# Scores of an mLSTM block: one 32-row matmul per head instead of a block-diagonal operand

## The edit

Each head gets a matmul of its own: 32 rows of kT against the same 32 rows of qT, 128 columns out. `q_blk`, its memset, its four DMAs per batch and their semaphores go. The scores of a whole row block t (eight heads, 1024 columns) lie in one two-bank tile, heads 2m and 2m+1 in different banks; they are issued in two halves of four heads, between the exponents. VectorE multiplies a row block at once, so there are two products of 1024 columns per batch instead of four of 512. Product 0 stands where product 0 stood, product 1 where product 3 stood, behind `log_forget`. The scores of block 1 wait for product 0 of the same batch, those of block 0 for product 1 of the batch before.

```diff
-        q_blk = sb("q_blk", [P, SLOTS, HPG, HG * T * P])
-        qk_ps = [pb("qk_ps0", [P, HPG, P]), pb("qk_ps1", [P, HPG, P])]
+        qk_ps = pb("qk_ps", [P, 2, HG * 2, P])
...
-            def q_blocks(b):
...
-                    for h in range(HPG):
-                        rows = slice(DH * h, DH * (h + 1))
-                        sp.dma_start(q_blk[rows, b.n0 % SLOTS, h],
-                                     qT[rows, b.n0 % SLOTS].rearrange("p g t i -> p (g t i)"))\
-                          .then_inc(blk_loaded[b.n0 % SLOTS], 16)
...
-            pool.memset(q_blk[:, :, :, :], 0.0).then_inc(preset, 1)
...
-            def product(b, i):
-                if b.exists():
-                    dve.wait_ge(masked[i], b.count())
-                    dve.wait_ge(qk_made[i], b.count())
+            def product(b, t):
+                if b.exists():
+                    for n in range(HG):
+                        dve.wait_ge(masked[t * HG + n], b.count())
+                    dve.wait_ge(qk_made[t], b.count())
                     wait(dve, cv_made, b + -1)
-                    dve.tensor_tensor(c_sb[:, i], d_sb[:, i], qk_ps[i % 2][:, :, :], ALU.mult)\
-                       .then_inc(c_done[i], 1)
+                    c, d = (x[:, t * HG:(t + 1) * HG].rearrange("p n (m j) s -> p (n m) j s", j=2) for x in (c_sb, d_sb))
+                    dve.tensor_tensor(c, d, qk_ps[:, :, :, :].rearrange("p j m s -> p m j s"), ALU.mult)\
+                       .then_inc(c_done[t], 1)
...
             def step(k):                                  # VectorE
-                product(k + -1, 2)
                 log_forget(k + 1)
-                product(k + -1, 3)
+                product(k + -1, 1)
                 z_absmax(k + -3)
...
-                product(k, 1)
                 gate_one(k + 2)
...
-            def scores(b, i):
...
+            def scores(b, t, half):
+                if b.exists():
+                    if half == 0:
+                        if t == 0:
+                            pe.wait_ge(kT_kept, b.count())
+                            pe.wait_ge(qT_kept, b.count())
+                            wait(pe, c_done[1], b + -1)
+                        else:
+                            pe.wait_ge(c_done[0], b.count())
                     else:
-                        pe.wait_ge(c_done[i - 2], b.count())
-                    cols = slice((n * T + t) * P, (n * T + t + 1) * P)
-                    pe.matmul(qk_ps[i % 2][:, :, :], kT[:, b.n0 % SLOTS, n, t, :], q_blk[:, b.n0 % SLOTS, :, cols],
-                              start=True, stop=True).then_inc(qk_made[i], 1)
+                        pe.wait_ge(qk_half[t], b.count())
+                    for n in range(HG):
+                        for j in range(2):
+                            h = 2 * half + j
+                            rows = slice(DH * h, DH * (h + 1))
+                            last = pe.matmul(qk_ps[:, j, n * 2 + half, :], kT[rows, b.n0 % SLOTS, n, t, :],
+                                             qT[rows, b.n0 % SLOTS, n, t, :], start=True, stop=True,
+                                             skip_group_check=True)
+                    last.then_inc(qk_made[t] if half else qk_half[t], 1)
...
             def step(k):                                  # TensorE
-                scores(k, 3)
                 columns_k(k + 4)
...
                 exponent(k + 1, 0)
                 z_columns(k + -2)
-                scores(k + 1, 0)
+                scores(k + 1, 0, 0)
                 exponent(k + 1, 1)
-                scores(k + 1, 1)
+                scores(k + 1, 0, 1)
                 linear(k + -2)
                 exponent(k + 1, 2)
                 decay_columns(k + 2)
-                scores(k + 1, 2)
+                scores(k + 1, 1, 0)
                 exponent(k + 1, 3)
+                scores(k + 1, 1, 1)
```

More of the change, by code:

```diff
@@ L190, in flamingo_program @@
         stored = [sem(f"stored{n}") for n in range(SLOTS)]
-        blk_loaded = [sem(f"blk_loaded{n}") for n in range(SLOTS)]
         arg_loaded = [[sem(f"arg{p}_loaded{n}") for n in range(2)] for p in range(PARTS)]
@@ L199, in flamingo_program @@
         cv_made = sem("cv_made")
-        arg_made, exp_done, masked, qk_made, c_done = (
-            [sem(f"{n}{i}") for i in range(4)]
-            for n in ("arg_made", "exp_done", "masked", "qk_made", "c_done"))
+        arg_made, exp_done, masked = (
+            [sem(f"{n}{i}") for i in range(4)] for n in ("arg_made", "exp_done", "masked"))
+        qk_half, qk_made, c_done = ([sem(f"{n}{t}") for t in range(T)] for n in ("qk_half", "qk_made", "c_done"))
         u_kept, ub_made, sq_done, ss_done = (sem(n) for n in ("u_kept", "ub_made", "sq_done", "ss_done"))
@@ L398, in step @@
                 load_ctx(k + 5)
-                q_blocks(k + 3)
                 exponent_operands(k + 2, 0)
@@ L551, in keep_kT @@
                     act.wait_ge(kT_made, g.count())
-                    wait(act, qk_made[3], g + -4)
+                    wait(act, qk_made[1], g + -4)
                     wait(act, pre_made, pair_of(g + -4))
@@ L559, in keep_qT @@
                     act.wait_ge(qT_made, g.count())
+                    wait(act, qk_made[1], g + -4)
                     wait(act, pre_made, pair_of(g + -4))
-                    wait_dma(act, blk_loaded, g + -4, copies=HPG)
                     act.activation(qT[:, g.n0 % SLOTS].rearrange("p g t i -> p (g t i)"), misc[g.n0 % 2][:, :],
@@ L598, in exponentials @@
                     act.wait_ge(arg_made[i], b.count())
-                    wait(act, c_done[i], b + -1)
+                    wait(act, c_done[i // HG], b + -1)
                     act.activation(d_sb[:, i], arg_ps[:, :, :], ACT.Exp).then_inc(exp_done[i], 1)
@@ L1178, in exponent @@
                       .then_inc(arg_made[i], 1)
-            def scores(b, i):
+            def scores(b, t, half):
                 if b.exists():
[L1182 to L1187, removed]
-                    else:
-                        pe.wait_ge(c_done[i - 2], b.count())
-                    cols = slice((n * T + t) * P, (n * T + t + 1) * P)
-                    pe.matmul(qk_ps[i % 2][:, :, :], kT[:, b.n0 % SLOTS, n, t, :], q_blk[:, b.n0 % SLOTS, :, cols],
-                              start=True, stop=True).then_inc(qk_made[i], 1)
+                    if half == 0:
[5 more added lines that the diff above has]
+                            pe.wait_ge(c_done[0], b.count())
+                    else:
+                        pe.wait_ge(qk_half[t], b.count())
[7 more added lines that the diff above has]
+                    last.then_inc(qk_made[t] if half else qk_half[t], 1)
             def weighted_values(b):
@@ L1204, in weighted_values @@
                         t, n = divmod(i, HG)
-                        pe.wait_ge(c_done[i], b.count())
+                        pe.wait_ge(c_done[t], b.count())
                         for h in range(HPG):
```

## What the kernel has to compute

```python
# 32 batches, S = 256 rows, E = 256 columns, 8 heads of 32; everything in fp32
log_D = jnp.where(mask, fg_mat + igate[..., None, :], -jnp.inf)
D = jnp.exp(log_D - max(log_D))
qk = einsum('bhsd,bhtd->bhst', q, k / sqrt(32))      # q = layernorm(x), k = v = ctx
C = qk * D
C_norm = C / (maximum(abs(sum(C)), exp(-max_log_D)) + EPS)
h = einsum('bhst,bhtd->bhsd', C_norm, v)
x = x + tanh(g) * multihead_layernorm(h, weight)
x = x + tanh(g2) * int8_linear(layernorm(x), rhs)
```

## The kernel as it stood

| | |
|---|---|
| time, median of 3 (lowest, highest) | 500.12 us (496.69, 503.78) |
| span of the profiled execution | 501.2 us |
| TensorE matmul, busy | 396.0 us (79%) |
| TensorE weight loads, busy | 245.4 us (49%) |
| VectorE busy | 419.2 us (84%) |
| ScalarE busy | 323.3 us (65%) |
| GpSimd busy | 304.9 us (61%) |
| chain that ended last | VectorE 33%, TensorE 26%, issue 24% |

### Its profile

One profiled execution on the slowest core, in us unless ns is written; L12 is line 12 of the kernel. 1 busy time (PEld: TensorE's weight loads), 2 busy tenths in 40 slices (PEclk: granted clock), 3 DMA queues, 4 the chain that ended last, 5 costly groups with the idle time before them and its releaser, 6 DMA issues.

```text
span 501.2 us, 11770 instructions
## 1 busy us (share of the span) xinstructions
PE 396.0 (79%) x2988; PEld 245.4 (49%) x2988; DVE 419.2 (84%) x1169; ACT 323.3 (65%) x851; POOL 304.9 (61%) x392
## 2 busy tenths in 40 slices
PE   1609798888878797988988798887878797988822
PEld 1405465555535463655555465554535464654410
DVE  2414859998899999998998998799999999899983
ACT  4515557766767686766767676676767686656532
POOL 8015547566685757566684666567685667676642
PEclk9999989988999899888899898899999899889965
DMA  6733222315224233315133233314334132311111
GB/s 163 209 115 89 87 88 86 110 47 150 62 75 140 65 106 107 106 45 150 60 101 111 67 106 107 106 42 128 85 93 122 45 99 73 86 44 44 44 63 42
DMA packets 47163, 45.99 MB, mean 92 GB/s; under 512 B 7768, under 2 KB 42684, under 8 KB 46908
## 3 DMA queue, kind: packets, MB, share of 16 engines
q1 hardware_dynamic: 47136, 45.69, 31.3%
HBM read 28.11 MB, written 8.39 MB: 73 GB/s over the span
## 4 chain that ended last, share of the span: by engine, by line
DVE 33%; PE 26%; issue 24%; POOL 4%; DMA 4%; ACT 4%; SPq 3%; DVEq 2%; POOLq 0%; ACTq 0%
DVE c_sb L881 9%; PE ub_ps L1238 5%; PE qk_ps L1191 5%; PE misc L1274 4%; DMA x_in<-x 4%; DVE lin L1062 3%; DVE n_eps L977 3%; PE misc L1222 2%; DVE n_inv L990 2%; PE u_ps L1208 2%; DVE lf L929 2%; DVE z_scale L1036 2%; DVEq L261 2%; DVE z_amax L1030 1%; PE arg_ps L1176 1%
## 5 line engine op out<-in xcount | busy, mean ns | idle before, releaser
L1191 PE MATMUL qk_ps<-q_blk,kT 128*128 128x512 f32 x256 | 142.2, 637 | 21.9 <-DVE c_sb L881 21.9
L455 POOL TENSOR_SCALAR_AFFINE_SELECT d_sb<-d_sb 128x256 f32<-128x256 f32 x128 | 54.1, 423 | 98.2 <-ACT d_sb L600 98.0
L881 DVE TENSOR_TENSOR c_sb<-d_sb,qk_ps 128x512 f32<-128x512 f32 x128 | 84.3, 668 | 2.3 <-issue 1.3
L600 ACT ACTIVATE d_sb<-arg_ps 128x512 f32<-128x512 f32 x128 | 75.7, 592 | 13.3 <-PE arg_ps L1176 13.2
L1208 PE MATMUL u_ps<-c_sb,v_row 128*32 128x128 f32 x1024 | 45.3, 284 | 27.2 <-DVE c_sb L881 26.4
L1191 PEld LDWEIGHTS qk_ps<-q_blk,kT 128*128 128x128 f32 x256 | 44.5, 197 | 41.1 <-DVE c_sb L881 34.8
L512 POOL TENSOR_TENSOR y<-y,w_head 128x512 f32<-128x512 f32 x32 | 40.8, 1275 | 19.5 <-DVE y L1021 19.4
L1176 PE MATMUL arg_ps<-arg_rhs,arg_lhs 114*128 114x512 bf16 x128 | 50.0, 391 | 0.1
L423 POOL TENSOR_TENSOR res<-res,lin 128x512 f32<-128x512 f32 x32 | 40.8, 1274 | 9.1 <-DVE lin L1062 9.1
L467 POOL TENSOR_SCALAR parts<-a_m 16x512 bf16<-16x512 f32 x16 | 9.7, 608 | 59.7 <-issue 34.3
L1208 PEld LDWEIGHTS u_ps<-c_sb,v_row 128*32 128x32 f32 x1024 | 23.2, 110 | 44.8 <-DVE c_sb L881 39.8
(11 more groups left out here) (116 smaller groups left out, 982.3 us busy)
## 6 DMA issues: line engine op xcount, KB each, us to landing
x_in<-x SPq DMA_DIRECT2D x32, 256.0 KB, 3.0
c_in<-ctx SPq DMA_DIRECT2D x32, 256.0 KB, 2.9
q_blk<-qT SPq DMA_DIRECT2D x128, 64.0 KB, 2.2
res<-x SPq DMA_DIRECT2D x32, 256.0 KB, 2.8
out<-res SPq DMA_DIRECT2D x32, 256.0 KB, 2.2
arg_rhs<-c_rhs SPq DMA_DIRECT2D x2, 912.0 KB
arg_lhs<-parts SPq DMA_DIRECT2D x48, 8.0 KB, 1.7
arg_rhs<-parts SPq DMA_DIRECT2D x48, 8.0 KB, 1.8
```

What stands on the lines that cost most here:

```text
L455: pool.affine_select(out=even, in_=even, compare_op=ALU.is_ge, fill=0.0, base=0, pattern=[[0, HPG], [2, P // 2]], channel_multiplier=-1)\
L600: act.activation(d_sb[:, i], arg_ps[:, :, :], ACT.Exp).then_inc(exp_done[i], 1)
L881: dve.tensor_tensor(c_sb[:, i], d_sb[:, i], qk_ps[i % 2][:, :, :], ALU.mult)\
L1191: pe.matmul(qk_ps[i % 2][:, :, :], kT[:, b.n0 % SLOTS, n, t, :], q_blk[:, b.n0 % SLOTS, :, cols], start=True, stop=True).then_inc(qk_made[ ...
```

## On the chip

The edit cost 4.9% of the run time.

The changed kernel takes 523.0 us (median of 4, 520.78 to 524.08) against 499.71 us before: ratio 1.049, 95% interval 1.0439 to 1.054. The profiled execution took 524.08 us at a span of 522.4 us. The mean granted TensorE clock fell from 0.924 to 0.800. Times are medians of the executions; where those of one kernel lie over 1.5% apart, their range is given with the median.

A forecast was written before the change was run, and what follows sets the result against it. The prediction took VectorE to set the pace where the change acts. Its losses less its savings came to about +0.45 us a batch, 14 us over 32 batches, on 499.71 us before: 514 us, from 496 to 530 us.

The forecast's parts named there:

- the wait for the second mask: Before product 0 on VectorE: needing both masks of its row block loses a mean 0.5 us a batch, net of shorter product.
- the sum: VectorE's losses and savings over the whole kernel together: about +0.45 us a batch, 14 us over 32 batches.
- VectorE saves 0.33 us a batch: VectorE's products: two of 1024 columns, about 1.17 us each, replacing four of 512 save 0.33 us a batch, 10.6 us overall.
- VectorE sets the pace, TensorE has time to spare: Where the change acts: VectorE 84% busy, score matmuls wait 21.9 us for products, so shorter score matmuls are worth little.
- The chain from the second product to the squares grows: Behind the second product: four more heads' weighted values cost up to 0.3 us in some steps, against 0.1 to 0.2 regained.

## Looking back

### Why the prediction came true, and where its reasons did not

The forecast was 514 us, 2.8% slower, in a range of 496 to 530 us; measured were 523.0 us, 4.9% slower. The direction and one of its reasons, the wait for the second mask, were right. That the time fell inside the range is in part luck: the sum had only losses on VectorE, 14 us in all, and the runs show a second one of about that size, TensorE's lower clock, of which the forecast says nothing.

**The main cause.** Two things the change does together cost the time. First, the scores of a row block now lie in one two-bank tile that TensorE gets back all at once, so the block-1 scores wait for the whole product 0, and that waits for a second mask: TensorE stands 47.4 us there instead of 21.9 us. Second, with the 32-row matmuls TensorE runs at half clock in stretches behind that wait (in the step examined, granted clock 0.50 behind it and 1.00 before it; mean of the run 0.800 instead of 0.924). Two products and the hand-over of the change with the old 128-row matmuls kept the clock at 0.939 and took 510.35 us, 12.6 us over the kernel before beside it, with the same wait (47.6 us). The change itself takes 523.0 us; so the 32-row matmuls and what comes with them, though busy 108.1 us instead of 142.2 us, cost some 13 us instead of saving any. From the other side: six 128-row matmuls per batch, added to the change just where TensorE waits, brought the clock back to 0.943 and the time to 504.65 us, no more than the 510.35 us with the old matmuls. Together these runs put the narrow matmuls' loss on the clock, and not on their own time.

**"The product waits for the second mask": right.** VectorE waits 30.1 us for masks ahead of its products, 0.94 us a batch; 1.0 us had been forecast in one kind of step and less in the other. With the product freed of the second masks (their effect left out of the result) the kernel took 498.44 to 512.75 us (median 509.09), 10 to 25 us less than the change. The forecast had put this loss at 0.5 us a batch, net of the shorter product, which is 16 us.

**"VectorE saves 0.33 us a batch": too much.** A 1024-column product takes 1.220 us, not 1.17, and the line fell from 84.3 to 78.1 us, 0.19 us a batch.

**"VectorE sets the pace, TensorE has time to spare": wrong for the changed kernel.** In the chain that ended last VectorE had 33% and TensorE 26% before, and 14% and 48% after. TensorE had little to spare even before: the kernel before with nothing changed but that both score banks come back together took 515.98 us, 3.9% more. The forecast followed the delay of product 0 along VectorE, into the small operations behind it, and not back to TensorE, which waits for that product before it may write the next scores. VectorE's small operations did not lose on balance but gained: its busy time fell by 22.6 us, only 6.2 us of it in the products (the shift of the input normalization alone went from 25.5 to 15.2 us). What it lost is idle time, 43.8 us, in waits for the masks (30.1 us) and for what TensorE now makes late: ahead of the operation that takes the gates' cumulative sums it waits 18.5 us instead of 1.2, ahead of the state 13.1 instead of 7.6. ScalarE copies both out of PSUM behind TensorE's matmuls. The first of the two, before and after:

```profile
L937 DVE TENSOR_TENSOR neg_a<-cs,gates 128x32 f32<-128x32 f32 x16 | 4.0, 253 | 1.2 <-ACT cs L665 1.2
...
L922 DVE TENSOR_TENSOR neg_a<-cs,gates 128x32 f32<-128x32 f32 x16 | 5.9, 369 | 18.5 <-ACT cs L648 18.5
```

**"The chain from the second product to the squares grows": not borne out.** VectorE's wait for the squares fell from 15.7 to 11.8 us; TensorE's own wait for products ahead of the weighted values fell from 26.4 to 7.6 us: it arrives there later.

**The clock was not forecast at all.** The Trainium skill, in TensorE: Matmul & The Clock Gate, section What's actually happening, says that "the default state is throttled, and activity releases the throttle". The trace agrees on the two levels: 0.50 and 1.00, with the lower one behind the wait. It also shows that a wait isn't needed: with the wait filled by 32-row matmuls, the clock in one stretch fell to 0.50 right after 9.50 us in which TensorE was busy throughout.

**A first theory of the cause fell too.** It held the merged product to be at fault. With four 512-column products put back and the rest of the change kept, the kernel took 555.32 us: the tile then comes back after product 1, which stands behind small VectorE operations that GpSimd's work holds up (one over 16 columns lasted 2.13 us), and TensorE waited 84.3 us. With the 128-row matmuls kept, the joint hand-over cost 515.98 us with four products and 510.35 us with two. It is the joint hand-over, not the merging, that costs; the merged product softens it.

**Wait or narrow matmuls?** Both have a part in the low clock. A wait can bring it with 128-row scores too: with two products and the old matmuls the clock was 0.50 behind one of 2.67 us, but stayed at 1.00 behind one of 1.29 us. Filling the wait with 32-row instead of 128-row matmuls gave 517.33 us at clock 0.877, between the change and the 504.65 us at 0.943, and there the clock also fell with no wait ahead. A kernel with 32-row matmuls run one by one through two banks in turn, with no wait for products left, had 0.669 and took 748.26 us; its time says nothing of the change.

**What stays open.** How the loss divides between the low clock and the waits. Without the second masks TensorE still waited 34.9 us and the clock stayed at 0.82 to 0.85, yet one execution took 498.44 us, no more than the kernel before. And whether the clock would fall in the changed kernel itself with its waits gone: the two kernels in which it fell without one have more 32-row matmuls, or run them one by one.

### What to carry to other kernels

When two buffers that take turns become one larger one, follow the hand-over back to the producer: it now waits for the consumer's last piece, and for everything that piece waits for (here 3.9% by itself, in the kernel with nothing else changed). Smaller matmuls on an engine are no gain until the granted clock behind them is looked at: here 34 us less busy time in one line went with a mean clock lower by 0.12, and TensorE's busy time as a whole rose from 396.0 to 419.9 us. And an engine that "waits anyway" before a change may be the one that sets the end after it.

### What the runs showed of the hardware

- Four heads of 32-row fp32 matmuls, 128 columns each, two row groups in turn, took 0.71 us at granted clock 1.00 and 1.22 us at 0.50; one 128-row matmul over the same 512 columns took 1.02 us (its two records) at 1.00. A quarter of the rows at work saved less than a third of the time.
- The same wait of about 1.25 us was followed, in the steps examined, by granted clock 0.50 in the kernel with 32-row scores and by 1.00 in the one with 128-row scores; a wait of 2.67 us was followed by 0.50 in the latter too. Matmuls added in the wait brought the mean clock to 0.943 over 128 rows and to 0.877 over 32 rows.
- With 32-row scores and 32-row matmuls in the wait, the granted clock fell from 1.00 to 0.50 after 9.50 us in which TensorE was busy throughout.
- A 16-column VectorE operation lasted 2.13 us in the kernel with four products and 32-row matmuls, where a GpSimd operation was already running and three more followed; it ended 0.02 us after the last of them. The same operation of the kernel before lasted 0.17 us where it began 0.02 us ahead of a GpSimd operation:

```profile
240.82 0.17 DVE L990 TENSOR_TENSOR n_inv<-n_inv 128x16 f32<-128x16 f32 x1
240.84 0.44 POOL L455 TENSOR_SCALAR_AFFINE_SELECT d_sb<-d_sb 128x256 f32<-128x256 f32 x1 [0.93 <-ACT d_sb L600]
```

The Trainium skill, in SBUF — State Buffer, section SBUF: two separate sides, describes the port pair that the two share as an exclusive lock and not a division of bandwidth; the trace agrees, with these numbers.
